# The last expert of a fused decoder: who normalizes the batches, and in how many banks and pieces

## The edit

In the last expert ScalarE, not VectorE, normalizes the batches, as x * rstd + shift, where GpSimd forms shift = -mean * rstd; ScalarE's program has the norm of batch n-2 behind its rounding copy of step n. From step 8 on the down products go round in four PSUM banks, not two, and from step 10 on they wait for a combining three half steps back, not one. The last batch's sums, root, norm and store are done in two halves of two tiles.

```diff
         def pool_rstd(pool, j):
+            q = j if j < 12 else j - 12
+            with_shift = j < 12 or j >= 24
...
-            if j < 12:
+            if with_shift:
                 pool.e.tensor_scalar(shift[:], mv[:, :, 0], -1.0, None, ALU.mult).then_inc(ln["neg"], 1)
...
+        def pool_rstd_half(pool, j, i):
+
+            v = slice(2 * i, 2 * i + 2)
+            q = j - 12 + i
+            pool.wait_ge(ln["ag"], 4 * j + 2 * i + 2)
+            if i == 0:
+                pool.wait_ge(ln["nrm"], 4 * j)
+            pool.e.tensor_scalar(rstd[:, v], mv[:, v, 1], LN_EPS, None, ALU.add).then_inc(ln["eps"], 1)
+            pool.e.tensor_scalar(shift[:, v], mv[:, v, 0], -1.0, None, ALU.mult).then_inc(ln["neg"], 1)
+            pool.wait_ge(ln["eps"], j + i + 1)
+            pool.e.tensor_tensor(rstd[:, v], rstd[:, v], ex[:, 0, 0:2], ALU.pow).then_inc(ln["pow"], 1)
+            pool.wait_ge(ln["neg"], q + 1)
+            pool.wait_ge(ln["pow"], q + 1)
+            pool.e.tensor_tensor(shift[:, v], shift[:, v], rstd[:, v], ALU.mult).then_inc(ln["rstd"], 1)
...
+        def act_norm_half(act, j, b, i):
+
+            act.wait_ge(ln["rstd"], j + i + 1)
+            for t in (2 * i, 2 * i + 1):
+                act.e.activation(x[:, 4 * b + t, :], x[:, 4 * b + t, :], ACT.Identity, bias=shift[:, t:t + 1],
+                                 scale=rstd[:, t:t + 1]).then_inc(ln["nrm"], 1)
...
-            A, V2 = one_bank[0:2], one_bank[6:8]
+            A, V2 = one_bank[0:2], [one_bank[6], one_bank[7], one_bank[0], one_bank[1]]
...
+            def down_bank(n, i):
+
+                return V2[(2 * n + i) % (2 if n < 8 else 4)]
...
-                        pe.wait_ge(s["acc"], 2 * (q - 1))
+                        pe.wait_ge(s["acc"], 2 * (q - 1) if n < 10 else 2 * (q - 3))
...
+                    if e_ == NE and nb > 1:
+                        act_norm(act, 22 + nb, nb - 2)
...
+                act_norm(act, 26, 2)
+                for i in range(2):
+                    act_norm_half(act, 27, 3, i)
...
+                        if (e_, nb) == (NE, 3):
+                            dve.wait_ge(s["acc"], 4 * n + 2 * i + 2)
+                            for t in (2 * i, 2 * i + 1):
+                                dve.wait_ge(ln["rstd"], 27)
+                                v.bn_stats(st6[:, t, :], x[:, 12 + t, :]).then_inc(ln["st"], 1)
+                            for t in (2 * i, 2 * i + 1):
+                                dve.wait_ge(ln["st"], 4 * 27 + t + 1)
+                                v.bn_aggr(mv[:, t, :], st6[:, t, :]).then_inc(ln["ag"], 1)
-                    if e_ == NE:
+                    if e_ == NE and nb < 3:
...
-                    if e_ == NE and nb > 1:
-                        dve_norm(dve, 22 + nb, nb - 2)
...
-                dve_norm(dve, 26, 2)
                 down(len(steps) - 1)
-                dve_norm(dve, 27, 3)
...
-                pool_rstd(pool, 27)
+                for i in range(2):
+                    pool_rstd_half(pool, 27, i)
...
-                for b in range(NB):
-                    sp.wait_ge(ln["nrm"], 4 * (24 + b) + 4)
-                    sp.e.dma_start(outv[:, 4 * b:4 * b + 4, :], x[:, 4 * b:4 * b + 4, :]).then_inc(s["o"], 16)
+                for t in (0, 4, 8, 12, 14):
+                    e = t + (4 if t < 12 else 2)
+                    sp.wait_ge(ln["nrm"], 4 * 24 + e)
+                    sp.e.dma_start(outv[:, t:e, :], x[:, t:e, :]).then_inc(s["o"], 16)
```

More of the change, by code:

```diff
@@ L131, in pool_rstd @@
             pool.wait_ge(g["ex"], 1)
-            if j < 12:
+            if with_shift:
                 pool.e.tensor_tensor(rstd[:], rstd[:], ex[:, 0, 0:4], ALU.pow).then_inc(ln["pow"], 1)
-                pool.wait_ge(ln["neg"], j + 1)
-                pool.wait_ge(ln["pow"], j + 1)
+                pool.wait_ge(ln["neg"], q + 1)
+                pool.wait_ge(ln["pow"], q + 1)
                 pool.e.tensor_tensor(shift[:], shift[:], rstd[:], ALU.mult).then_inc(ln["rstd"], 1)
@@ L2104, in down @@
                             for k, (h, v) in enumerate(((0, 0), (0, 1), (1, 0))):
-                                r = pe.e.matmul(V2[q % 2][:, j * D:(j + 1) * D], H[n % 3][h][:, rows], VP[e_ % 3][v][:],
+                                r = pe.e.matmul(down_bank(n, i)[:, j * D:(j + 1) * D], H[n % 3][h][:, rows], VP[e_ % 3][v][:],
                                                 start=k == 0, stop=k == 2)
@@ L2191, in down @@
                             t = 4 * nb + 2 * i + j
-                            src = V2[(2 * n + i) % 2][:, j * D:(j + 1) * D]
+                            src = down_bank(n, i)[:, j * D:(j + 1) * D]
                             if e_ > 0:
@@ L2286, in sp_prog @@
                 outv = out.rearrange("b (i p) d -> p (b i) d", p=P)
-                for b in range(NB):
-                    sp.wait_ge(ln["nrm"], 4 * (24 + b) + 4)
-                    sp.e.dma_start(outv[:, 4 * b:4 * b + 4, :], x[:, 4 * b:4 * b + 4, :]).then_inc(s["o"], 16)
-                sp.wait_ge(s["o"], 16 * NB)
+                for t in (0, 4, 8, 12, 14):
+                    e = t + (4 if t < 12 else 2)
+                    sp.wait_ge(ln["nrm"], 4 * 24 + e)
+                    sp.e.dma_start(outv[:, t:e, :], x[:, t:e, :]).then_inc(s["o"], 16)
+                sp.wait_ge(s["o"], 16 * 5)
             return pe_prog, act_prog, dve_prog, pool_prog, sp_prog
```

## What the kernel has to compute

```python
def _L1_ffn_ref(x, gate_w, w_gate, w_up, w_down, sw_gate, sw_up, sw_down):
    ...                       # E = 16 routed experts of width 128, 8 of them weighted per token
    combine = jnp.sum(jax.nn.one_hot(topk_idx, E) * topk_w[..., None], axis=1)
    g = jnp.einsum('nd,edh->neh', xf, w_gate)
    u = jnp.einsum('nd,edh->neh', xf, w_up)
    y = jnp.einsum('neh,ehd->ned', jax.nn.silu(g) * u, w_down)
    routed = jnp.einsum('ned,ne->nd', y, combine)
    shared = jax.nn.silu(xf @ sw_gate) * (xf @ sw_up) @ sw_down
    return (routed + shared).reshape(b, l, d)
...
x = _layernorm(x + _L1_ffn_ref(x, ...))    # (x - mean) / sqrt(var + 1e-5); this is the output
```

## Where the time went without the edit

| | |
|---|---|
| time, median of 3 runs | 2683.62 us (2678.96 to 2684.1) |
| the profiled execution's own time | 2683.07 us |
| its span in the profile | 2681.3 us |
| mean granted TensorE clock | 0.949 of full speed |
| busy share of the span | TensorE 93%, VectorE 56%, ScalarE 49%, GpSimd 48% |
| 2600 to 2640 us: TensorE busy, granted clock | 40.00 of 40.00 us, 1.00 |
| 2658 to 2681 us: TensorE busy, VectorE busy, ScalarE busy, GpSimd busy | 4.63, 15.74, 1.23, 5.03 us of 23.00 |

### One profiled run, no edit

How to read it: one execution, slowest core, us unless ns; L and a number is a source line. 1 busy time by engine, 2 the same in 40 slices (tenths; PEclk the granted TensorE clock), 3 DMA queues, 4 the chain that set the end, 5 groups by cost and what they waited for, 6 DMA issues and landing times.

```text
span 2681.3 us, 42001 instructions
## 1 busy us (share of the span) xinstructions
PE 2489.1 (93%) x15874; PEld 1641.2 (61%) x15878; DVE 1503.1 (56%) x3440; ACT 1310.4 (49%) x2050; POOL 1276.0 (48%) x890
## 2 busy tenths in 40 slices
PE   6986999999999999999699999777999999989997
PEld 3433565565566555655599999745433343468886
DVE  3553555555555555554644454456678777555556
ACT  3554444444444444444255555323487777743332
POOL 5775566666766666566133333352332322134443
PEclk9997999999999999999699999889699899989998
DMA  2001000000000000000689999410010000000000
GB/s 109 10 14 56 13 19 28 13 20 13 28 13 21 19 13 13 20 7 1 242 327 337 337 333 339 157 48 2 26 29 20 20 18 13 15 23 24 24 18 32
DMA packets 61370, 188.71 MB, mean 70 GB/s; under 512 B 22616, under 2 KB 36592, under 8 KB 50288
## 3 DMA queue, kind: packets, MB, share of 16 engines
q1 hardware_dynamic: 55280, 168.70, 17.8%
q0 software_dynamic: 3584, 9.84, 1.3%
q10 hardware_dynamic: 2304, 7.49, 0.7%
HBM read 173.80 MB, written 9.70 MB: 68 GB/s over the span
## 4 chain that ended last, share of the span: by engine, by line
PE 80%; DVE 7%; POOL 5%; issue 4%; ACT 4%; DMA 0%; POOLq 0%; ACTq 0%; DVEq 0%; SPq 0%
PE PS L1505 10%; PE PS L689 8%; PE PS L672 7%; PE PS L2117 6%; PE PS L720 6%; PE PS L1119 4%; PE PS L1134 4%; PE PS L730 4%; PE PS L1517 4%; PE PS L2105 3%; PE PS L704 3%; PE PS L1152 3%; PE PS L753 2%; PE PS L676 2%; PE PS L1164 2%
## 5 line engine op out<-in xcount | busy, mean ns | idle before, releaser
L953 POOL TENSOR_TENSOR x_A<-x_A,x_P 128x1024 f32<-128x1024 f32 x190 | 450.9, 2373 | 206.1 <-ACT x_P L800 192.1
L880 DVE CUSTOM_DVE_ANT_0 x_junk<-PS,x_mb 128x512 bf16<-128x512 f32 x512 | 331.0, 685 | 352.0 <-PE PS L704 351.8
L800 ACT ACTIVATE x_P<-PS,x_kb 128x1024 f32<-128x1024 f32 x256 | 272.1, 1112 | 224.6 <-PE PS L676 224.4
L1256 DVE TENSOR_REDUCE y_Mx<-PS 128x1 f32<-128x512 f32 x512 | 324.2, 684 | 100.8 <-PE PS L1152 98.9
L1206 ACT ACTIVATE y_P<-PS 128x1024 f32<-128x1024 f32 x256 | 257.3, 1025 | 97.0 <-PE PS L1134 94.5
L1505 PE MATMUL PS<-m_xt,m_w 128*128 128x128 f32 x2496 | 288.0, 277 | 0.6 <-issue 0.6
L1505 PEld LDWEIGHTS PS<-m_xt,m_w 128*128 128x128 f32 x2496 | 284.8, 193 | 0.9 <-issue 0.9
L689 PE MATMUL PS<-x_P,x_V 128*64 128x512 f32 x1024 | 247.1, 604 | 0.0
L672 PE MATMUL PS<-x_Q,x_K 64*128 64x512 f32 x1536 | 230.2, 403 | 0.0
L1731 POOL TENSOR_TENSOR m_hp<-m_h,m_hp 128x512 fp32r<-128x512 f32 x78 | 99.0, 1270 | 266.1 <-ACT m_hp L1595 266.1
L2117 PE MATMUL PS<-n_xp,n_wp 128*128 128x512 f32 x816 | 201.8, 397 | 4.3 <-POOL n_wp L2240 4.3
(11 more groups left out here) (332 smaller groups left out, 4492.1 us busy)
## 6 DMA issues: line engine op xcount, KB each, us to landing
m_w<-in_m_w SPq DMA_DIRECT2D x39, 2048.0 KB, 8.1
m_v<-in_m_w SPq DMA_DIRECT2D x39, 1024.0 KB, 10.0
x_w<-in_x_w SPq DMA_DIRECT2D x32, 384.0 KB, 3.0
ys<-m_yb SPq DMA_DIRECT2D x39, 128.0 KB, 9.6
n_wg<-in_n_w SPq DMA_DIRECT2D x17, 256.0 KB, 2.6
x_cT<-in_ctxT SPq DMA_DIRECT2D x4, 1024.0 KB, 5.2
y_c<-in_ctxT SPq DMA_DIRECT2D x6, 512.0 KB, 3.6
n_wd<-in_n_w SPq DMA_DIRECT2D x17, 128.0 KB, 2.3
```

The lines of the kernel that those rows point to most:

```text
L800: act.e.activation(Pt[gt % 6][:], PS[:, 2 * i:2 * i + 2, :], ACT.Exp, bias=kb[u // 8 % 2][:, kt:kt + 1], scale=scale).then_inc(s["exp"], 1)
L880: dve.e.tensor_tensor_reduce(junk[j % 2][:], ring.bank("max", v, j), mb[b % 2][:, half * 512:half * 512 + 512], 1.0, -3e38, ALU.add, ALU.m ...
L953: pool.e.tensor_tensor(A[u % 2][:], Pt[(gt - 1) % 6][:] if kt == 1 else A[u % 2][:], Pt[gt % 6][:], ALU.add).then_inc(s["add"], 1)
L1256: dve.e.tensor_reduce(Mx[v % 2][:, h, qt, half:half + 1], ring.bank("max", v, j), AX.X, ALU.max).then_inc(s["red"], 1)
```

## Expected

A serial VectorE chain with GpSimd's root sets the end while TensorE waits; last norm near 2671.8 instead of 2677.9, plus a smaller last store, gains about 6.5 us. Predicted 2677.0 us, from 2673.0 to 2681.5.

## Measured

New time over old: 0.9966, so close to no change.

The kernel with the change took 2673.12 us (median of ten runs, 2657.49 to 2675.52). Ten runs of the kernel before, taken beside it, have a median of 2680.5 us (2678.14 to 2684.1): 7.4 us less. The ratio is 0.9966 (95% interval 0.9951 to 0.9981): faster by 0.34%, with 0.19% to 0.49%. One run at 2657.49 us pulls the ratio; that of the medians is 0.9972. The profiled execution took 2674.95 us, its span is 2673.1 us, and the mean granted TensorE clock is 0.949, as before.

The account below looks back on a forecast made before the run.

Parts of the forecast that it names:

- the last store: After the last norm: a smaller last store lands in 2.9 us at most; whole gain about 6.5 us.
- VectorE's serial chain: End of last expert: VectorE combines, sums, normalizes, with GpSimd's reciprocal root between; TensorE waits, idling 5.41 us before last down product.
- batch 0's norm: Last expert, kernel before: this norm holds VectorE 2.51 us; batch-1 sums start only at 2658.32.
- room for the norm of batch 0: On ScalarE, that norm fits between its copy of batch 2 and the last Silu, delaying that by some 0.35 us.
- the last gated product 2.5 us earlier: Last expert: VectorE combines batch 1 at 2655.3, so this product starts near 2659.1 instead of 2661.61.
- the last down product 4.4: On TensorE, after copy, GpSimd's batch-1 root and split: starts near 2662.0 instead of 2666.41, 4.4 us earlier.
- the last norm's end some 6.1: End of the GpSimd and ScalarE chain: last norm ends near 2671.8 where it ended at 2677.9.
- a gain of 4 to 5 us: Nearer miss than no gain: two half roots and the wait for batch 2's norm stand one after the other.
- the sum: Closing chain: batch 2's norm to 2667.3, two half roots to about 2670.2 to 2671.1, last half norm about 1.1 us.
- The forecast's way to no gain: ScalarE reloads its table between Silu and Identity: four or five 1.28 us loads, to about 2684 us; called unlikely.
- four banks for no gain: Down products up to the last expert: four banks only relax a wait, TensorE is full, nothing on the path changes.

## Looking back

### Why the prediction was right in its mechanism and 3.9 us too high in its time

The main cause of the measured 7.4 us: in the last expert a norm that waits for GpSimd's root no longer stands in VectorE's queue ahead of the combining and of the last gated product. With ScalarE's norms alone, on two banks and with the last batch whole, the end came 6.82 us sooner; the whole change gave 7.28 us. With the norms left on VectorE and only moved behind the combining it came 5.10 us sooner: the waits for the root ahead of the norms fell from 4.7 to 1.5 us, and the norms' own time from 7.5 to 6.2. All this is counted in the traces, one execution each, from the start of the last expert's first combining (the mark), up to which the kernels do the same work in the same order but for the banks of the down products.

- The step that failed is the one that turns the gain into a time. The forecast, 2677.0 us, stands 6.6 below 2683.62, the median of three runs. Ten runs of the same kernel have a median of 2680.5: the base was 3.1 us too high, and seen from 2680.5 the forecast time leaves a gain of 3.5 us where 7.4 were measured. That 3.1 and 0.8 of gain make the 3.9 us between 2677.0 and 2673.12.
- Within the gain the mis-sized term is the last store. The forecast had the last norm 6.1 us earlier and the whole gain at about 6.5, which leaves 0.4 for a last store of half the size; it gave that store as "2.9 us at most" and said nothing of where the 0.4 come from. The store of 256 KB landed in 2.1 us where one of 512 KB takes 2.9, and from the last norm's end to the end of the span it took 2.53 us and not 3.40: 0.87 us. With the 6.41 us by which the last norm came sooner, that makes the 7.28.
- The forecast said that VectorE's serial chain sets the end, with TensorE waiting. That was right: before, TensorE idled 6.7 us in two waits for the combining; after, it idles 2.3 us in one wait, for GpSimd's split.
- It gave batch 0's norm as holding VectorE for 2.51 us, without taking that time apart. The first of its four tiles took 1.54 us, the others about 0.40, and the first ended 0.14 us after GpSimd's split of a hidden tile that ran beside it. ScalarE's norm took 2.08 us beside such a split and 2.08 without.
- It said that ScalarE has room for the norm of batch 0 between its copy and the last Silu, which would start some 0.35 us late. The last up product ended at 2657.14 us and that Silu started at 2657.43, 0.29 us later, where it was 0.04 before.
- In the kernel before, the combining of batch 1 started 7.34 us after that of batch 0, behind a norm that idled 0.65 us for its root and then took 2.51; with the norms moved behind the combining it started after 4.18 us. The Trainium skill (PSUM — Partial Sum Buffer, Engine vs sequencer instructions) says that the queues of ScalarE, VectorE and GpSimd are strictly first in, first out. The trace agrees: with the norm ahead of it, the combining started only as the norm ended.
- It put the last gated product 2.5 us earlier, the last down product 4.4 and the last norm's end some 6.1 (2677.9 to 2671.8). Measured from the mark: 2.65, 4.63 and 6.41 us.
- It named a gain of 4 to 5 us as the nearer way to be wrong, because the two half roots and the wait for batch 2's norm stand one after the other. They did stand so, but the sum already held them: from the end of batch 2's norm to the start of the last half norm it took 3.37 us, where the sum had 2.9 to 3.8.
- The forecast's way to no gain, that ScalarE loads its function table between Silu and Identity, did not occur: norm and Silu stand next to each other in the timeline with no load between, and ScalarE's loads in this stage number two, as before. The Trainium skill (ScalarE: Activation LUTs, Table sets: the hidden batching unit) says that cheap functions such as identity are in every table set; the trace agrees for the set that holds Silu, with no load of 1.28 us.
- The forecast took the four banks for no gain, and that was right: the whole change with two banks ended 23.05 us after the mark, with four 23.04.
- The halves alone, on the kernel before, gave 1.45 us; beside ScalarE's norms they give 0.46. There the first half root starts 16.20 us after the mark, as the whole root does without the halves, although its sums were ready 1.20 us sooner: it waits until ScalarE's norm of batch 2 has read the tiles of roots and shifts. So two half roots in a row end the last norm 0.32 us later, and only the smaller last store makes up for it. What a second pair of these tiles would give, no run shows.

What stays open: one run in ten took 2657.49 us, with a mean granted clock of 0.955 where the others had 0.947 to 0.950. No trace of it was kept.

### What to carry to other kernels

In an engine's program, an instruction that waits for another engine holds up all behind it: before moving work to an idle engine, look whether its place in the queue, ahead of work that others wait for, is the cost. Here, in the traces, the move within the queue gave 5.10 us and the other engine 1.72 more; ten timed runs of the move alone show 0.01% to 0.20%, which holds the 5.10 us (0.19%) but does not prove them. A split of the last piece pays in the last store, but not where the step between (here GpSimd's root) takes nearly as long for a half as for the whole, and where the first half cannot start sooner because its buffer is still being read. And where a gain of some us sits at the end of a long kernel, count it in the traces from a common mark: the marks of these six traces lie between 2647.73 and 2652.60 us, a scatter as large as most of the effects.

### What the runs showed of the hardware that was not expected

- GpSimd's power over 2 columns took 0.71 us, over 4 columns 1.04; the whole root with the shift 1.57 us for a half (2666.26 to 2667.83) against 1.88 for a batch in an earlier norm (1276.49 to 1278.37). Halving the width saved a sixth.
- VectorE's norm of one tile of 128 x 256 took about 0.40 us by itself, and 0.70 to 1.54 us where GpSimd's split of a hidden tile ran beside it. In the four such cases of the kernel before and of the one with the norms moved behind the combining it ended 0.14 to 0.16 us after the split.
- The last down product got shorter by itself, 2.56 us where it was 2.90 before. The windows below (us: busy time and count of each engine, granted clock, DMA share, GB/s) give the kernel before in its last down product, and the kernel after in the beginning and the end of its own:

```profile
2666.40:2669.40 3.00, 2.90 (x12) 2.61 (x12) 2.33 (x10) 0.00 (x0) 0.46 (x2) 0.50 0.50 175
```

```profile
2660.80:2662.20 1.40, 1.34 (x8) 1.34 (x9) 1.24 (x8) 0.90 (x2) 0.10 (x2) 0.69 0.00 0
2662.20:2663.50 1.30, 1.22 (x6) 0.93 (x5) 0.86 (x2) 0.00 (x0) 1.22 (x3) 0.50 0.66 223
```

Before, after 5.41 us of idling, all of it ran at a granted clock of 0.50, the lower level (1.2 GHz). After, with 2.29 us of idling, it began at the higher level (2.4 GHz; a granted clock of 1.00 in its first 0.4 us) and fell to the lower one on the way. A shorter wait ahead of a product can give back some of the product too. It did not with the norms on VectorE behind the combining: after 3.23 us of idling the product took 2.93 us, all of it at 0.50.
